# Routing weights read back over 128 partitions, mask of the first keys built first, and new order tables

## The edit

- Read-back of the combine weights: for F0, one transfer writes rows to all 128 partitions (both halves) where two wrote 64 each, and the pieces are of 2, 2, 4, 4, 4 rows where they were 4 of 4 rows. F1 has pieces of 2, 2, 4 where it had two of 4. The store to DRAM in F0 is one transfer in place of two.
- The loads of the expert weights of F1 and F2 also wait for the last piece of a group-0 read-back.
- The broadcast load of the bias rows stands three loads later.
- The mask `diag` is built by a GpSimd program of its own, ahead of the ones written into `vd`, and the `resets` come later.
- For group 0 of A0, the half y = 1 of each key tile is spread by VectorE, the half y = 0 by GpSimd.
- All order tables are new; the diff shows only their first lines.

```diff
 SPREADS = {F0: 16, F1: 8, F2: 8}
 PRODS = 14
-SPREAD_PIECES = {F0: 4, F1: 2}
+SPREAD_PIECES = {F0: ((0, 2), (2, 4), (4, 8), (8, 12), (12, 16)), F1: ((0, 2), (2, 4), (4, 8))}
...
 TENSOR_ORDER = """
-keysA0*2 A0.0*2 keysA0 A0.0 keysA1 keysA2*2 A0.0 keysA2 A0.0 keysA2 keysA1 A0.0*2 keysA2 A0.0 keysA3 keysA2*3
+keysA0*2 A0.0 keysA0 A0.0 keysA2 A0.0 keysA1 keysA2*2 A0.0 keysA2 A0.0 keysA2 keysA1 A0.0*2 keysA2 A0.0 keysA3 keysA2
...
 VECTOR_ORDER = """
-padded context normA0.0*2 context normA0.0 padded normA0.0 normA0.1*2 padded A0.0*4 rows normA0.1*2 A0.0*4 normF0.0*3
+context normA0.0 padded normA0.0 context normA0.0 padded normA0.0 padded spread*2 normA0.1 A0.0 normA0.1 A0.0 rows
...
 POOL_ORDER = """
-constants*2 normA0.0 resets constants*2 spreadA0.0.0 spreadA0.0.1 constants spreadA0.1.0 normA0.1 normA0.0
+constants*2 normA0.0 diagonal spreadA0.0.0 constants spreadA0.0.1 spreadA0.1.0 spreadA0.1.1 normA0.1 normA0.0
...
-    sp.dma_start(K.rows[:, :], A["rows"].to_broadcast([P, N_ROWS])).then_inc(K.rows_loaded, 16)
     load(K.cT[A1][0:DC, :], "ctxT", K.ctxT_loaded)
     load(K.w_c[0:DC, :], "w_c", K.w_c_loaded)
     load(K.router[:, :], "router", K.router_loaded)
+    sp.dma_start(K.rows[:, :], A["rows"].to_broadcast([P, N_ROWS])).then_inc(K.rows_loaded, 16)
     load_experts(F0)
     load(K.w_x[:, :], "w_x", K.w_x_loaded)
     mask = A["mask"].rearrange("(t b) k -> b t k", b=2)
...
             .then_inc(K.mask_loaded, 16)
     spread_weights(nc, sp, K, F0, 0)
     sp.wait_ge(K.k3T_psum, 1)
+    sp.wait_ge(K.c_loaded[F0][0][-1], 16)
     load_experts(F1)
     spread_weights(nc, sp, K, F0, 1)
     spread_weights(nc, sp, K, F1, 0)
     sp.wait_ge(K.down_done.sem, K.down_done.ended(F0, 1))
+    sp.wait_ge(K.c_loaded[F1][0][-1], 16)
     load_experts(F2)
     load(K.w1, "experts_up_3", K.experts_loaded[F3])
     load(K.w2, "experts_down_3", K.experts_loaded[F3])
...
 def spread_weights(nc, sp, K, p, g):
 
-    V, E, n = K.v[p], EXPERTS[p], SPREAD_PIECES[p]
+    V, E = K.v[p], EXPERTS[p]
     sp.wait_ge(K.cwT_ready.sem, K.cwT_ready.value(p, g, 1))
-    m = 2 if p == F0 else 1
-    for x in range(m):
-        sp.dma_start(K.scratch[p][g][x * E // m:(x + 1) * E // m, :], K.cw_rows[x:E:m, :]).then_inc(K.c_stored.sem, 16)
+    m = E // SPREADS[p]
+    rows = K.scratch[p][g].rearrange("(x r) q -> x r q", x=m)
+    sp.dma_start(rows.rearrange("x r q -> r x q"), K.cw_rows[0:E, :]).then_inc(K.c_stored.sem, 16)
     before = previous(p, g, (F0, F1))
     if before:
         sp.wait_ge(K.hid_made.sem, K.hid_made.ended(*before))
     sp.wait_ge(K.c_stored.sem, K.c_stored.ended(p, g))
-    rows, each = K.scratch[p][g], SPREADS[p] // n
-    for i in range(n):
-        for x in range(m):
-            part = half(x) if m == 2 else slice(0, P)
-            first = x * SPREADS[p] + i * each
-            sp.dma_start(V.c[part, i * each:(i + 1) * each, :],
-                         rows[first:first + each, :].unsqueeze(0).to_broadcast([P // m, each, GC]))\
-                .then_inc(K.c_loaded[p][g][i], 16)
+    for i, (lo, hi) in enumerate(SPREAD_PIECES[p]):
+        sp.dma_start(V.c[:, lo:hi, :].rearrange("p r q -> p (r q)"),
+                     rows[:, lo:hi, :].rearrange("x r q -> x (r q)").unsqueeze(1).to_broadcast([m, P // m, (hi - lo) * GC]))\
+            .then_inc(K.c_loaded[p][g][i], 16)
...
         pool.wait_ge(K.s_psum.sem, K.s_psum.value(*before, i + 1))
     else:
-        pool.wait_ge(K.fill, DIAG_FILLED)
-    for y in range(2):
-        last = pool.tensor_tensor(V.kbd[i][:, y, :, :], K.kT[p][:, t, y, :].unsqueeze(1).to_broadcast([P, HP, SEQ]),
-                                  K.diag[:, :].unsqueeze(2).to_broadcast([P, HP, SEQ]), ALU.mult)
+        pool.wait_ge(K.diag_steps, DIAG_FILLED)
+        if i:
+            pool.wait_ge(K.fill, VD_FILLED)
+    for y in range(1 if (p, g) == (A0, 0) else 2):
+        last = keys_spread(pool, K, p, i, t, y)
     last.then_inc(K.kbd_ready.sem, 1)
+
+
+def keys_spread(engine, K, p, i, t, y):
+
+    return engine.tensor_tensor(K.v[p].kbd[i][:, y, :, :], K.kT[p][:, t, y, :].unsqueeze(1).to_broadcast([P, HP, SEQ]),
+                                K.diag[:, :].unsqueeze(2).to_broadcast([P, HP, SEQ]), ALU.mult)
+
+
+def first_keys_spread_vector(nc, dve, K):
+
+    for i in range(TG):
+        yield
+        if i == 0:
+            dve.wait_ge(K.k_ready, 1)
+            dve.wait_ge(K.diag_steps, DIAG_FILLED)
+        keys_spread(dve, K, A0, i, i, 1).then_inc(K.first_kbd, 1)
 
 
 S_SMALL = ((CA, CB), (CC, CD))
...
 
     def scores(i):
         pe.wait_ge(K.kbd_ready.sem, K.kbd_ready.value(p, g, i + 1))
+        if (p, g) == (A0, 0):
+            pe.wait_ge(K.first_kbd, i + 1)
         banks = S_SMALL[i]
         kbd = V.kbd[i].rearrange("p y h k -> p y (h k)")
         for y in range(2):
...
             continue
         yield
         pool.wait_ge(K.prod_made.sem, K.prod_made.value(p, g, j + 1))
-        piece, fresh = divmod(r, SPREADS[p] // SPREAD_PIECES[p])
-        if fresh == 0 and (p == F0 or (j - SH) % 2 == 0):
-            pool.wait_ge(K.c_loaded[p][g][piece], 32 if p == F0 else 16)
+        starts = [lo for lo, _ in SPREAD_PIECES[p]]
+        if r in starts and (p == F0 or (j - SH) % 2 == 0):
+            pool.wait_ge(K.c_loaded[p][g][starts.index(r)], 16)
         prod = V.prod[chunk_number(p, g, j) % PRODS]
         pool.tensor_tensor(prod, prod, V.c[:, r, :], ALU.mult).then_inc(K.hid_made.sem, 1)
-VD_FILLED, DIAG_FILLED, FILLED = 3, 7, 8
+VD_FILLED, FILLED, DIAG_FILLED = 2, 3, 5
 
 
 def constants_pool(nc, pool, K):
...
     pool.wait_ge(K.ctx_steps, 2 * TILES + 1)
     power(nc, pool, K, K.crstd[:, 1, :], K.crstd[:, 0, :], K.ctx_factors)
     yield
-    pool.memset(K.diag[:, :], 1.0).then_inc(K.fill, 1)
-    pool.wait_ge(K.fill, 2)
+    pool.wait_ge(K.fill, 1)
+    pool.wait_ge(K.kbd_ready.sem, K.kbd_ready.value(A0, 0, 1))
     for h in range(2):
         for p in (A0, A1):
             last = pool.memset(K.vd[p][half(h), :, :, :, h * (DH + 1) + DH].rearrange("p t y j -> p (t y) j"), 1.0)
     last.then_inc(K.fill, 1)
     yield
+    pool.memset(K.vd[A2][:, :, :, :, DH2].rearrange("p t y j -> p (t y) j"), 1.0)
+    pool.memset(K.vd[A3][:, :, :, :, DH2].rearrange("p t y h -> p (t y) h"), 1.0)
+    pool.memset(K.mb[:, :, SEQ:KEYS3], 0.0).then_inc(K.fill, 1)
+
+
+def diagonal_pool(nc, pool, K):
+
+    yield
+    pool.memset(K.diag[:, :], 1.0).then_inc(K.diag_steps, 1)
+    pool.wait_ge(K.diag_steps, 1)
     for y in range(2):
         dg = K.diag[half(y), :]
         pool.affine_select(out=dg, in_=dg, compare_op=ALU.is_ge, fill=0.0, base=0,
-                           pattern=[[-DH, HP]], channel_multiplier=1).then_inc(K.fill, 1)
-    pool.wait_ge(K.fill, 5)
+                           pattern=[[-DH, HP]], channel_multiplier=1).then_inc(K.diag_steps, 1)
+    pool.wait_ge(K.diag_steps, 3)
     for y in range(2):
         dg = K.diag[half(y), :]
         pool.affine_select(out=dg, in_=dg, compare_op=ALU.is_ge, fill=0.0, base=DH - 1,
-                           pattern=[[DH, HP]], channel_multiplier=-1).then_inc(K.fill, 1)
-    yield
-    pool.wait_ge(K.fill, DIAG_FILLED)
-    pool.memset(K.vd[A2][:, :, :, :, DH2].rearrange("p t y j -> p (t y) j"), 1.0)
-    pool.memset(K.vd[A3][:, :, :, :, DH2].rearrange("p t y h -> p (t y) h"), 1.0)
-    pool.memset(K.mb[:, :, SEQ:KEYS3], 0.0).then_inc(K.fill, 1)
+                           pattern=[[DH, HP]], channel_multiplier=-1).then_inc(K.diag_steps, 1)
 
 
 def resets_pool(nc, pool, K):
```

More of the change, by code:

```diff
@@ L77 @@
-A3.1*2 F3.0*2 A3.1*3 F3.0 A3.1*5 F3.0 F3.1*29
+keysA0*2 A0.0 keysA0 A0.0 keysA2 A0.0 keysA1 keysA2*2 A0.0 keysA2 A0.0 keysA2 keysA1 A0.0*2 keysA2 A0.0 keysA3 keysA2
+A0.1 keysA2 frontF0.0 keysA3 frontF0.0 keysA3 upF0.0*2 A0.1 upF0.0 A0.1 frontF0.0 upF0.0 A0.1 downF0.0 upF0.0*3 A0.1
+upF0.0*2 A0.1 upF0.0 A0.1 upF0.0 downF0.0 A0.1 upF0.0*2 downF0.0*2 upF0.0 downF0.0 upF0.0 downF0.0*3 frontF0.1 upF0.0
+frontF0.1 downF0.0 upF0.0 downF0.0 upF0.1 downF0.0*6 upF0.1 downF0.0 upF0.1*2 frontF0.1 upF0.1 downF0.1 A1.0 upF0.1
@@ new lines @@
+A1.0 upF0.1 A1.0 upF0.1*2 A1.0 upF0.1 downF0.1*3 upF0.1 A1.0 downF0.1*3 A1.0*2 upF0.1 downF0.1 A1.0 upF0.1 A1.0*2
+upF0.1 A1.0 upF0.1 A1.0 upF0.1 downF0.1 upF0.1 downF0.1*3 frontF1.0 downF0.1*2 upF1.0 frontF1.0 downF0.1 upF1.0
+downF0.1*2 upF1.0*4 A1.1 upF1.0 frontF1.0 A1.1 upF1.0 A1.1 upF1.0 A1.1 downF1.0 upF1.0*3 downF1.0*2 A1.1 downF1.0*3
+A1.1 upF1.0 A1.1 upF1.0 A1.1 upF1.0 downF1.0 A1.1*2 downF1.0 upF1.0 A1.1 downF1.0*2 A1.1 upF1.0*2 downF1.0*3 frontF1.1
+downF1.0*2 frontF1.1 upF1.1*2 downF1.0*3 upF1.1 frontF1.1 upF1.1*2 downF1.1*2 A2.0 upF1.1 A2.0*2 upF1.1 A2.0*2
@@ new lines @@
+upF1.1*2 downF1.1 A2.0 upF1.1 A2.0 upF1.1 A2.0 upF1.1 A2.0*2 upF1.1 A2.0*2 upF1.1*2 downF1.1 A2.0 upF1.1 downF1.1*3
+upF1.1*2 frontF2.0 downF1.1*2 frontF2.0 downF1.1*9 upF2.0 frontF2.0*2 upF2.0 downF2.0 A2.1 upF2.0 A2.1*2 downF2.0
+frontF2.0 A2.1*2 upF2.0 downF2.0 frontF2.0 upF2.0 frontF2.0 A2.1 upF2.0 downF2.0 upF2.0 A2.1*2 upF2.0 A2.1*2 upF2.0
```

(62 more changed lines are left out.)

## The computation

```
x = x + tanh(g_xattn[i]) * attention_i(layernorm(x), context)
x = x + tanh(g_ffn[i])   * experts_i(layernorm(x))

attention_0: LN of both sides, q,k,v = projections, 16 heads of dim 8, softmax, no output projection
attention_1: the same form with an output projection; attention_2: 8 heads of 64
attention_3: latents over context and latents, RMS norms of q and k, a mask, 2 heads of 64
experts_0 (128 wide, 32 experts of 64, top 6 in 4 of 8 groups, plus a shared one):
    routed += c[:, None] * (silu(xf @ gate.T) * (xf @ up.T)) @ down.T    for every expert, c = combine weight
experts_1 (8 experts of 256, top 2, shared): the same, weight c per token and expert
experts_2 (8 experts of 128, top 2); experts_3 (top 2, with a layer norm of the hidden values)
```

## The kernel as it stood

| | |
|---|---|
| measured, median of 3 | 270.3 us |
| profiled execution | 269.15 us |
| its span on the slowest core (core 5) | 267.4 us |
| spans of the eight cores | 263.1 to 267.4 us |
| mean granted TensorE clock of core 5 | 0.978 |
| TensorE matmul busy | 243.3 us (91%) |
| VectorE busy | 193.5 us (72%) |
| ScalarE busy | 111.3 us (42%) |
| GpSimd busy | 105.9 us (40%) |
| DMA moved | 19.51 MB, mean 73 GB/s |
| chain that ended last | PE 66%, DVE 14%, DMA 7%, issue 5%, POOL 4% |

### One profiled run, no edit

The page is one execution under the profiler, slowest core; times in us unless marked ns, Lnnn a source line. Parts: engine busy times, 40 slices in busy tenths (PEclk is TensorE's granted clock), DMA queues, the critical chain, the costliest instruction groups (busy, mean ns, idle before and its releaser), DMA issues.

```text
span 267.4 us, 5593 instructions; the slowest of 8 cores (263.1 to 267.4 us)
## 1 busy us (share of the span) xinstructions
PE 243.3 (91%) x2000; PEld 196.7 (74%) x2000; DVE 193.5 (72%) x685; ACT 111.3 (42%) x259; POOL 105.9 (40%) x163
## 2 busy tenths in 40 slices
PE   7699999899899999999999999999989997786783
PEld 7347767689767997679988899778956784465573
DVE  5867699667989669884786967746566587747963
ACT  2468554332136314443224432255335722662362
POOL 2765303863249951075424455520036224412330
PEclk9999999799999999999999999999979999999888
DMA  5994003994047000492004000000000000000001
GB/s 152 267 368 142 0 0 106 228 344 178 1 131 190 2 0 1 136 332 116 0 11 151 2 0 0 4 0 2 2 0 1 2 1 0 0 2 1 1 12 29
DMA packets 6091, 19.51 MB, mean 73 GB/s; under 512 B 1600, under 2 KB 2544, under 8 KB 5680
## 3 DMA queue, kind: packets, MB, share of 16 engines
q1 hardware_dynamic: 6064, 19.16, 23.3%
HBM read 18.81 MB, written 0.34 MB: 72 GB/s over the span
## 4 chain that ended last, share of the span: by engine, by line
PE 66%; DVE 14%; DMA 7%; issue 5%; POOL 4%; ACT 2%; SPq 0%; POOLq 0%; DVEq 0%
PE ps L1663 13%; PE ps L1689 12%; PE ps L1664 11%; DMA work<-c_scratch 5%; PE ps L891 3%; PE ps L731 3%; PE ps L882 2%; PE ps L874 2%; PE ps L1104 1%; PE ps L1145 1%; PE ps L2091 1%; PE ps L1064 1%; PE ps L2076 1%; DMA c_scratch<-cw_rows 1%; POOL raw L663 1%
## 5 line engine op out<-in xcount | busy, mean ns | idle before, releaser
L1772 POOL TENSOR_TENSOR work<-work 128x256 f32<-128x256 f32 x64 | 45.4, 728 | 46.2 <-DMA work<-c_scratch 25.2
L1736 ACT ACTIVATE work<-ps 128x256 f32<-128x256 f32 x88 | 33.4, 382 | 65.1 <-PE ps L1664 64.8
L1785 DVE SCALAR_TENSOR_TENSOR work<-work,ps 128x256 f32<-128x256 f32 x88 | 36.5, 414 | 19.2 <-ACT work L1736 18.2
L1689 PE MATMUL ps<-raw,work 128*128 128x128 f32 x352 | 48.7, 278 | 1.6 <-POOL work L1772 1.6
L1689 PEld LDWEIGHTS ps<-raw,work 128*128 128x128 f32 x352 | 44.9, 192 | 5.2 <-POOL work L1772 2.4
L1663 PE MATMUL ps<-yT_expert,raw 128*128 128x256 f32 x144 | 45.3, 397 | 0.8 <-ACT vd L1305 0.6
L1664 PE MATMUL ps<-yT_expert,raw 128*128 128x256 f32 x144 | 43.8, 386 | 0.0
L1792 DVE SCALAR_TENSOR_TENSOR work<-work,ps 128x256 f32<-128x256 f32 x88 | 36.5, 415 | 1.7
L1664 PEld LDWEIGHTS ps<-yT_expert,raw 128*128 128x128 f32 x144 | 27.9, 194 | 3.9
L1663 PEld LDWEIGHTS ps<-yT_expert,raw 128*128 128x128 f32 x144 | 23.5, 192 | 5.2 <-DVE work L1792 1.8
L663 POOL TENSOR_TENSOR raw<-raw,minus_half 128x2 f32<-128x2 f32 (+3 forms) x13 | 10.8, 836 | 32.9 <-DVE raw L695 18.3
(11 more groups left out here) (252 smaller groups left out, 443.9 us busy)
## 6 DMA issues: line engine op xcount, KB each, us to landing
work<-c_scratch SPq DMA_DIRECT2D x16, 256.0 KB, 6.0
raw<-in_experts SPq DMA_DIRECT2D x3, 1152.0 KB, 14.1
raw<-in_experts SPq DMA_DIRECT2D x4, 768.0 KB, 9.8
work<-c_scratch SPq DMA_DIRECT2D x4, 512.0 KB, 5.8
raw<-in_experts SPq DMA_DIRECT2D x2, 960.0 KB, 13.2
w_x<-in_w_x SPq DMA_DIRECT2D x1, 896.0 KB, 16.7
w_c<-in_w_c SPq DMA_DIRECT2D x1, 576.0 KB, 8.9
raw<-in_experts_up SPq DMA_DIRECT2D x1, 512.0 KB, 11.4
```

The source lines that it names most:

```text
L1689: last = nc.tensor.matmul(d_bank[:, i * P:(i + 1) * P], prod[:, i * P:(i + 1) * P], weight(K, p, j, 2), start=False, stop=j == J - 1 and i ...
L1736: act.activation(V.th[n % 3], K.bank[up_bank(p, g, j)][:, 0:GC], ACT.Tanh, scale=0.5).then_inc(K.th_ready.sem, 1)
L1772: pool.tensor_tensor(prod, prod, V.c[:, r, :], ALU.mult).then_inc(K.hid_made.sem, 1)
L1785: dve.scalar_tensor_tensor(out=V.gate[n % 2], in0=V.th[n % 3], scalar=1.0, in1=bank[:, 0:GC], op0=ALU.add, op1=ALU.mult).then_inc(K.gate_m ...
```

## Expected

TensorE was taken as the bound, busy 243.3 of 267.4 us. Gains of 1.2 + 2.8 + 0.2 = 4.2 us, less 0.7 us for reshuffled orders, gave 266.8 us, range 263.5 to 270.2 us.

## On the chip

The edit cost 20.6% of the run time.

The changed kernel takes 325.27 us (median of 4 runs, 323.96 to 326.19), the kernel before 269.32 us in the same rounds (268.19 to 271.52). The ratio is 1.206, 95% interval 1.201 to 1.212: about 56 us slower, where 3.5 us faster had been forecast.

The account below looks back on a forecast made before the run.

Parts of the forecast that it names:

- one transfer to all 128 partitions: First spread of the routing weights: one transfer of two rows to all partitions should land about 2.5 us earlier.
- The first piece: First routing-weight spread: half as many bytes before GpSimd may start, part of landing about 2.5 us earlier.
- The wait and the clock behind it: TensorE's 1.21 us wait for GpSimd at 48.9 us and the clock fall behind it (1.64 us) go: 2.8 us.
- The start: First scores: earlier mask and key halves on two engines start them near 11.7 us, not 13.31; 1.2 us counted.
- loading the second layer's expert weights some 5 us later: Second layer's expert weights wait for the spread, perhaps 5 us, but are used some 40 us later: no cost.
- The way against the forecast that it thought strongest: New orders leave a wait elsewhere and the clock falls there, once or twice for about 3 us each: about 273 us.

## Looking back

### Why the prediction was wrong

**The main cause.** The prediction said that one transfer to all 128 partitions would bring the routing weights back about 2.5 us earlier than two transfers of 64. That is the step that failed: it never asked how many DMA engines would carry the merged read. Its source has the two halves' rows as its slowest dimension, two blocks; it runs on 2 of 16 engines. The trace after shows a DMA share of 0.13, two packets in flight at once, 52.4 GB/s and 10.0 us for each 512 KB, some 40 us for the 2 MB of a group, twice. With that read alone put back to two transfers of 64 partitions the kernel took 273.63 us in place of 325.27 us; with that read alone put into the kernel before, it took 322.21 us. With the rows stored twice, so that the merged read has four blocks, it was 5.0 to 6.4 us for 512 KB, a share of 0.26 and 286.79 us; with the rows stored eight times, sixteen blocks, the share was 0.90 to 0.95. The rate follows the number of blocks, not the number of partitions, nor the size of the pieces, which were the same in all but one of these.

The Trainium skill, "DMA: Bandwidth & Descriptors", section "Why a DMA increments its semaphore by 16 and not by 1", says that a DMA is spread over the largest number of engines, up to 16, that divides the slowest dimension other than 1 on both sides. These runs agree: 2 blocks give a share of 0.13, 4 blocks 0.26, 16 blocks 0.90 to 0.95.

**How 10 us a piece becomes 56 us.** GpSimd can't scale a chunk before its row is there, and the down projection waits for GpSimd: 25.3 us of direct waits in the trace after. When the order table has no other chunk left, TensorE stops: from 62 to 78 us it worked 2.93 us. Behind such gaps the granted clock is 0.50 (1.2 GHz), and TensorE's busy time rose from 243.3 to 259.3 us. The second group waits again, and its store, issued behind the second layer's expert loads, takes 7.51 us to land, where the first group's took 1.92 us. Of the two losses, idle time is 40.6 us and slower matmuls 16.0 us.

**The first piece.** The prediction took half the bytes before the first product to mean 2.5 us earlier. Even with split reads (all else as changed, but two transfers of 64 partitions for a piece), where the first piece has 256 KB in place of 512 KB, GpSimd's first product with the routing weights began at 48.68 us in the median of the eight cores, and at 47.83 us before. From the first read's issue to the product it was 5.4 us before and 5.1 us with split reads (medians of the cores), so halving the bytes saved 0.3 us and not 2.5 us; the reads were issued 1.3 us later, which more than ate it.

**The wait and the clock behind it.** The prediction read a 1.21 us wait and a fall of the clock to 0.50 from the slowest core's rows, and counted 2.8 us for removing them. Both were there on that core alone. The stretch from 48 to 56 us of the kernel before, core by core (three of the eight; columns as in the stretches: us, busy of TensorE, its weight loads, VectorE, ScalarE, GpSimd, granted clock, DMA share, GB/s):

```profile
core 4: us, PE busy (x) PEld busy (x) DVE busy (x) ACT busy (x) POOL busy (x), PEclk, DMA share, GB/s
48.00:56.00 8.00, 7.66 (x95) 6.74 (x96) 5.66 (x17) 3.06 (x7) 7.41 (x12) 1.00 0.98 252
...
core 5: us, PE busy (x) PEld busy (x) DVE busy (x) ACT busy (x) POOL busy (x), PEclk, DMA share, GB/s
48.00:56.00 8.00, 7.12 (x60) 6.01 (x60) 3.72 (x11) 2.50 (x5) 7.63 (x11) 0.79 0.97 261
...
core 6: us, PE busy (x) PEld busy (x) DVE busy (x) ACT busy (x) POOL busy (x), PEclk, DMA share, GB/s
48.00:56.00 8.00, 8.00 (x98) 7.05 (x99) 6.03 (x18) 3.29 (x7) 7.47 (x11) 1.00 1.00 234
```

Seven cores have a granted clock of 1.00 there and at most 0.7 us without work for TensorE; only core 5 has 0.79. With split reads all eight cores were busy for the whole 8.00 us at clock 1.00, so the wait and the fall did go; whether the smaller piece or the new orders took them away, no run separates. It could hardly show in the time: core 5 had the longest span, 267.4 us, but another core had 266.9 us without that fall of the clock, so mending core 5 alone was worth 0.5 us at most.

**The start.** The prediction let VectorE take its half of the first keys as soon as kT, the transposed keys, was there, and counted 1.2 us gained. GpSimd did have its half about a microsecond after kT. But VectorE's order has the 1.34 us memset of w_c ahead of its half, and TensorE's order has a product that needs w_c ahead of the scores. kT itself came 0.4 us later (10.97 against 10.59 us, medians of the cores): VectorE's new order puts two memsets, of 0.27 and 0.48 us, between the statistics of the context and its normalization, where they had been done before the context arrived. The first scores came at 14.73 us in the median of the cores of the changed kernel and at 15.14 us with split reads, against 13.59 us before: 1.1 to 1.5 us lost where 1.2 us were to be gained.

**What held in part.** The prediction said that loading the second layer's expert weights some 5 us later would cost nothing. With the slow reads it became 41 us (issued at 88.06 us, 46.95 us before). No wait of TensorE in the trace after is put down to these weights. But the second group's store was issued behind their 3.4 MB and its reads came 5.8 to 7.8 us after it, where with split reads the reads that wait for that store were issued 2.0 us after it on every core: 4 to 6 us lost by another path, depending on the core. The way against the forecast that it thought strongest, a wait somewhere else followed by a fall of the clock, has the form of what happened, but it was looked for in the order tables and put at 3 us once or twice. That its 273 us is near the 273.63 us of split reads is luck: no clock fall of that size stands behind it, as the mean granted clock there, 0.980 over the eight cores, is that of the kernel before.

**What stays open.** With split reads the kernel is still 4.1 us slower than before. In the profiled executions the mean span of the eight cores grew by as much, from 265.3 to 269.5 us: TensorE had nothing to do for 25.4 us in place of 23.3 us, and the same 2000 matmuls took 244.1 us in place of 242.0 us. Of the added idle time 1.4 us lie between 12 and 48 us, where the late first scores are, 0.6 us between 73 and 110 us, 0.4 us from there to 180 us and 0.7 us behind 180 us; up to 12 us and from 48 to 73 us there is less than before, by 0.8 and 0.3 us. The stores of routing weights come later (the first by 1.8 us, the second by 2.2, the third by 5.2 and the fourth by 4.9 us, medians of the cores), but the order tables place them, and TensorE is idle for so little between the second and the third that most of their delay is other work done first, not time lost. Which part of the new orders causes the added idle time, and why the matmuls took 2 us longer, wasn't tried.
